# A graph and feature kernel on one core: node chunks loaded by SyncE two ahead, one more dense superblock beside the flag gathers, and 946 of the 1,000 output gathers in a loop on GpSimd

**Trace summary.** How to read it: one execution, slowest core, us unless ns; L and a number is a source line. 1 busy time by engine, 2 the same in 40 slices (tenths; PEclk the granted TensorE clock), 3 DMA queues, 4 the chain that set the end, 5 groups by cost and what they waited for, 6 DMA issues and landing times.

```text
span 3714.5 us, 66199 instructions
## 1 busy us (share of the span) xinstructions
PE 3321.5 (89%) x16014; PEld 1661.4 (45%) x16014; DVE 3151.9 (85%) x7109; ACT 2541.7 (68%) x5447; POOL 2756.9 (74%) x2005
## 2 busy tenths in 40 slices
PE   1278788995999999999999999999999999999990
PEld 0145453442445454444444444444444444444440
DVE  3777878995878788999999999999999999999980
ACT  2134446783767677778778778778778778777771
POOL 1167678877868585888888878787788778787876
PEclk9988889997999999999999999999999999999995
DMA  3243432222222222222222222222222222222211
GB/s 113 101 102 96 106 97 65 50 55 45 53 58 44 63 53 57 59 52 51 59 52 51 59 52 52 59 51 53 59 50 53 59 49 54 59 48 55 59 31 12
DMA packets 117246, 222.41 MB, mean 60 GB/s; under 512 B 83675, under 2 KB 89739, under 8 KB 100740
## 3 DMA queue, kind: packets, MB, share of 16 engines
q1 hardware_dynamic: 39655, 184.58, 14.5%
q0 software_dynamic: 69680, 19.34, 8.2%
q10 hardware_dynamic: 7780, 17.00, 1.8%
HBM read 205.55 MB, written 13.04 MB: 59 GB/s over the span
## 4 chain that ended last, share of the span: by engine, by line
POOL 57%; PE 18%; issue 15%; DMA 5%; DVE 2%; another core or an unknown queue 2%; ACT 0%; POOLq 0%; ACTq 0%; SPq 0%; DVEq 0%
POOL keys L545 37%; PE bank L807 9%; POOL sqj L545 6%; POOL gdst L545 6%; POOL yd_d L652 5%; PE bank L736 3%; DMA nodemem<-in_node 3%; POOL wide L545 2%; PE bank L751 2%; DMA cxp_d<-wide 1%; PE bank L781 1%; PE bank L787 1%; PE bank L739 1%; POOL nodemem L545 1%
## 5 line engine op out<-in xcount | busy, mean ns | idle before, releaser
L807 PE MATMUL bank<-wide,T 125*128 125x500 f16 x11620 | 2671.1, 377 | 96.5 <-DVE wide L1501 86.9
L1501 DVE TENSOR_SCALAR wide<-wide 125x1000 f16<-125x1000 f16 x5270 | 2282.2, 475 | 190.7 <-PE bank L807 178.8
L807 PEld LDWEIGHTS bank<-wide,T 125*128 125x128 f16 x11620 | 1112.6, 99 | 1482.9 <-issue 188.7
L545 POOL DMA_INDIRECT keys<-out_d,ends x1000 | 1378.4, 1378 | 346.5 <-issue 346.5
L958 ACT ACTIVATE wide<-dist,one 125x1000 f16<-125x1000 f16 x540 | 606.7, 1123 | 64.1 <-PE bank L807 33.6
L949 ACT ACTIVATE dist<-wide 125x1000 f16<-125x1000 f16 x540 | 553.7, 1025 | 64.5 <-DVE wide L1445 61.9
L545 POOL DMA_INDIRECT wide<-T_d,slot_cate x272 | 362.8, 1334 | 209.4 <-issue 158.3
L887 ACT ACTIVATE wide<-bank,sc_i 64x500 f32<-64x500 f32 x250 | 165.5, 669 | 336.5 <-PE bank L807 336.3
L906 ACT ACTIVATE wide<-wide,b,g 128x500 f32<-128x500 f32 x250 | 200.6, 802 | 152.5 <-DVE wide L1458 148.6
L545 POOL DMA_INDIRECT sqj<-dis_d,listmem x160 | 235.5, 1472 | 62.4 <-issue 60.0
L787 PEld LDWEIGHTS bank<-wm,wide 128*125 128x125 f32 x2000 | 260.8, 192 | 36.5 <-ACT wide L906 3.6
(11 more groups left out here) (221 smaller groups left out, 2186.3 us busy)
## 6 DMA issues: line engine op xcount, KB each, us to landing
wide<-cate_d SPq DMA_DIRECT2D x125, 1220.7 KB
keys<-out_d,ends POOLq DMA_INDIRECT x1000
nodemem<-in_node ACTq DMA_DIRECT2D x50, 312.5 KB, 3.8
wide<-cxp_d SPq DMA_DIRECT2D x750, 15.6 KB
cxp_d<-wide SPq DMA_DIRECT2D x3, 1953.1 KB
wide<-T_d,slot_cate POOLq DMA_INDIRECT x272, 5.1
wide<-in_cont SPq DMA_DIRECT2D x1, 3906.2 KB
u_d<-nodemem POOLq DMA_DIRECT2D x3, 976.6 KB, 6.1
```

Source lines behind the costliest of these rows:

```text
L545: G.indirect_dma_start(out=out, out_offset=None, in_=table, in_offset=bass.IndirectOffsetOnAxis(index, 0)).then_inc(done, 16)
L807: ins = mm(psA[q][b][:, 0:BLK], lhsT=T16[:, j, c, :], rhs=onehot[kt % RING][:, b * BLK:(b + 1) * BLK], start=kt == 0, stop=kt == count - 1 ...
L1501: made = V.tensor_scalar(onehot[kt % RING], cate_b[q][:, c, :], float(P * jj), None, ALU.is_equal)
```

**Starting point.**

| | us |
|---|---|
| time, median of 3 runs (lowest to highest) | 3714.64 (3708.25 to 3716.25) |
| the profiled execution's own time | 3716.37 |
| its span in the profile | 3714.5 |
| TensorE matmuls, busy | 3321.5 (89%) |
| VectorE, busy | 3151.9 (85%) |
| ScalarE, busy | 2541.7 (68%) |
| GpSimd, busy | 2756.9 (74%) |

**Task.**

```python
src, dst = edge_index[0], edge_index[1]
deg  = segment_sum(ones(E), dst, N)
dis  = where(deg > 0, rsqrt(max(deg, 1)), 0)
norm = dis[src] * dis[dst]
x = node_emb; out = x / 4
for _ in range(3):
    x = segment_sum(x[src] * norm[:, None], dst, N)
    out = out + x / 4
ce       = cate_table[cate_features.T] * (cate_features.T != 0)[..., None]
cate_emb = layer_norm(ce.reshape(E, 5 * D) @ Wc + bc)
cont_emb = layer_norm(batch_norm(cont_features.T) @ Wq + bq)
seq      = layer_norm(relu(concat([cate_emb, cont_emb], 1)) @ Wm + bm)
y        = concat([out[src], out[dst], seq], 1) @ Wf + bf
```

**Modification.** The loads of the node chunks move from ScalarE, at five points of a superblock, to SyncE's queue: two chunks ahead of the first superblock and then each as soon as its buffer's last reader is done. One plain superblock is added between the flags and the active list; the total stays 125. Of the 1,000 src gathers the first 54 stay as they were. The other 946 go through two buffers of 22 columns: 22 ahead of a loop, then 21 turns of 2 x 22. The indices are copied to a small tile (`take_slots`), since their place depends on the turn, and the gathered columns are copied from there to `ys` (`drain`), both by GpSimd.

```diff
+GS = 22
+GSL = 12
+GS_TURNS = 21
+GS_FIRST = COLS - (2 * GS_TURNS + 1) * GS
...
-    plan += [(1, [dict(cats=(0, 1), flags=True)]), (1, [dict()]), (1, [dict(scale=True)])] + [(1, [dict()])] * 7
+    plan += [(1, [dict(cats=(0, 1), flags=True)]), (1, [dict()]), (1, [dict(scale=True)])] + [(1, [dict()])] * 8
...
-AT_NODES_LOAD = (0, 1, 12, 20, 28)
...
+        slot_s = [sb(f"slot_src{h}", [P, GS], i32) for h in range(2)]
+        gs = [sb(f"gs{h}", [P, GS]) for h in range(2)]
...
+            def load_nodes(m):                      # SyncE
+                if m >= 2:
+                    sp.wait_ge(s_nfree[m % 2], m // 2 + PRIME)
+                sp.dma_start(nchunk[m % 2], node_emb[:, m * (NPAIR * P):(m + 1) * (NPAIR * P)].rearrange(
+                    "k (h p) -> k h p", p=P)).then_inc(s_nch[m % 2], 16)
...
             load_features(0, 0)
             load(1, 1)
+            for m in range(2):
+                load_nodes(m)
...
                 load(i + 1, 1 - q)
+                if project is not None:
+                    for m in range(len(AT_NODES) * project + 2, min(len(AT_NODES) * (project + 1) + 2, len(AT_NODES) * (RS_DEG - 1))):
+                        load_nodes(m)
...
-                for c in range(2 * ROUND, COLS):
+                for c in range(2 * ROUND, GS_FIRST):
                     gather(ys[:, c:c + 1], out_d[0], ends[:, 0, c:c + 1], s_sg[c % 2])
+                both_ends = ends[:, :, :].rearrange("p a c -> p (a c)")
+                def take_slots(h, at):
+                    G.tensor_copy(slot_s[h][:, :], both_ends[:, ds(at, GS)]).then_inc(s_slots_s[h], 1)
+                def gathers(h, t0, t1):
+                    for t in range(t0, t1):
+                        gather(gs[h][:, t:t + 1], out_d[0], slot_s[h][:, t:t + 1], s_gs[h])
+                def drain(h, at):
+                    G.tensor_copy(ys[:, ds(at, GS)], gs[h][:, :]).then_inc(s_gsfree[h], 1)
+                take_slots(1, GS_FIRST)
+                take_slots(0, GS_FIRST + GS)
+                pool.wait_ge(s_slots_s[1], 1)
+                gathers(1, 0, GS)
+                with pool.Fori(0, GS_TURNS) as r:
+                    for h in range(2):
+                        pool.wait_ge(s_slots_s[h], r + (1 + h))
+                        pool.sem_inc(s_own["pool"], 1)
+                        pool.wait_ge(s_gsfree[h], r + h)
+                        pool.sem_inc(s_own["pool"], 1)
+                        gathers(h, 0, GSL)
+                        pool.wait_ge(s_gs[1 - h], r * (16 * GS) + 16 * GS)
+                        pool.sem_inc(s_own["pool"], 1)
+                        drain(1 - h, r * (2 * GS) + (GS_FIRST + h * GS))
+                        take_slots(1 - h, r * (2 * GS) + (GS_FIRST + (2 + h) * GS))
+                        gathers(h, GSL, GS)
+                pool.wait_ge(s_gs[1], 16 * GS * (GS_TURNS + 1))
+                drain(1, GS_FIRST + 2 * GS_TURNS * GS)
                 for h in range(2):
+                    pool.wait_ge(s_slots_s[h], GS_TURNS + 1)
                     pool.wait_ge(s_dsc[h], rounds * (16 * TOP))
...
-            def load_nodes(project, r, s):          # ScalarE
-                buf, used = node_step(project, s)
-                act.wait_ge(s_nfree[buf], used + PRIME)
-                act.sem_inc(s_own["act"], 1)
-                act.dma_start(nchunk[buf], node_emb[:, ds(r * (len(AT_NODES) * NPAIR * P) + s * (NPAIR * P), NPAIR * P)].rearrange(
-                    "k (h p) -> k h p", p=P)).then_inc(s_nch[buf], 16)
...
-                    if project is not None and kt in AT_NODES_LOAD:
-                        load_nodes(project, graph[1], AT_NODES_LOAD.index(kt))
...
                 for h in range(2):                  # VectorE, at the end
-                    dve.wait_ge(s_sg[h], 16 * COLS // 2)
+                    dve.wait_ge(s_sg[h], 16 * GS_FIRST // 2)
+                    dve.wait_ge(s_gsfree[h], GS_TURNS + h)
```

More of the change, by code:

```diff
@@ L358, in rec_kernel @@
         s_sg = [sem("s_gathered0"), sem("s_gathered1")]
+        s_gs = [sem(f"s_turn_gathered{h}") for h in range(2)]
+        s_slots_s, s_gsfree = [sem(f"s_slots_ready{h}") for h in range(2)], [sem(f"s_turn_taken{h}") for h in range(2)]
         s_dis, s_disst, s_merged = sem("dis_ready"), sem("dis_stored"), sem("lists_merged")
```

**Effect.** The kernel now needs 0.73% less time.

The changed kernel takes 3685.54 us (median of 5 runs, 3677.87 to 3693.76) against 3714.64 us; the ratio is 0.9927, 95% interval 0.9917 to 0.9938. The profiled execution took 3683.9 us, with a span of 3682.1.

The account below looks back on a forecast made before the run. GpSimd sets the end, as VectorE's last step waits 70.6 us for it. 3715 - 40 (node loads) + 0 (superblock) + 12 (loop) = 3687, another 4 off for the last gathers: 3683 us, range 3640 to 3725.

Parts of the forecast that it names:

- the node loads: Superblocks ahead of the degrees: with chunks two ahead, TensorE's ten waits, 41.8 us, should go; -40 us.
- the added superblock: Between flags and active list: fills most of VectorE's 39.0 us wait for the flags; about 0 us at the end.
- the loop: Src gathers: long gaps -40 us, 43 halves +47 us, the end +5 us; as a whole +12 us.
- everything behind gains the waits in full: After the node chunk waits: flags and output gathers follow them, -40 us.
- GpSimd makes these flags and takes as long as before: Flag stage: the added superblock only shortens the dense stream, which has slack; about 0 us at the end.
- a loop is fetched once: Gathers: straight code's long gaps of about 3.8 us, some 45 us, nearly all vanish in a loop; -40 us.
- 1.1 us for each half of a turn: Loop of src gathers: 43 halves, each with two copies, three waits and register arithmetic; +47 us.
- The way to slower that was named: Loop: each jump back costs a fetch of about 3.8 us, 80 us not saved, near 3763; slower 0.12.
- the 5 us for the end: End of the kernel: the last gathers must land and be copied before the load of `yd`; +5 us.
- The 4 us for more gathers beside an idle VectorE: Last gathers: more run beside an idle VectorE, at 1.20 instead of 1.31 us; another 4 us off.

**Why the prediction was right in its sum and wrong in its terms.**

The sum was 3683 us and the kernel took 3685.54. That it came so near is luck: the node loads gave 13 us less than their price, the added superblock cost 11 us that were priced at nothing, and the loop came out 22 us better.

**The main cause: the early node loads.** The prediction gave 40 us for the ten waits of TensorE for a node chunk, 41.8 us in all. The mechanism was right: with the loads on SyncE alone the kernel took 3686.95 us against 3713.87, 26.9 us less, and no wait for a chunk is left. The size was off by a third. The step that missed is that everything behind gains the waits in full. A superblock fell from 36.1 us to 32.7 in the changed kernel's trace, 3.4 us where 4.2 were waited, and the first of the ten came 5.5 us later than before. That late start goes with the clock: from 215 to 230 us TensorE was busy all the time and was granted 0.54 of full speed, near the lower of its two levels (1.2 of 2.4 GHz), where it had been granted 1.00 before. With fewer table rows gathered it was granted 1.00 there too, and the first copy came 9.0 us earlier than in the changed kernel. A longer wait of VectorE for a load of category rows (8.9 us instead of 5.8) stood in both, so it does not explain the late start. Why the clock fell is not shown: from 205 to 215 us TensorE was busy 7.6 us in the changed kernel, 7.9 with fewer table rows and 10.0 before. From 240 to 525 us, most of the ten superblocks, the clock rose instead, from 0.85 to 0.93, and the matmuls of the category products took 398 ns instead of 412; so part of the gain is that matmuls ran faster, in a stretch where TensorE no longer waited for chunks. The Trainium skill, "Trainium Architecture — The Big Picture", section "What this means for kernel authors", says that TensorE runs at 1.2 or 2.4 GHz depending on recent activity; these rows agree.

What limits these superblocks next is not shown by a test of its own. Gathering 15 instead of 20 table-row tiles per superblock left the spacing at 33.7 us, so it is not GpSimd's gathering. VectorE and TensorE were busy for 87% and 86% of the stretch in the changed kernel, which makes them the next to look at.

**The added superblock was priced at 0 and cost 10.7 us.** Alone it took the kernel to 3724.52 us. The step "GpSimd makes these flags and takes as long as before" failed. With the superblock the flag gathers' busy time rose from 235.5 to 240.4 us and the gaps among them from 60.0 to 65.6, and the stage of the dst gathers grew from 286.2 to 290.3 us. The prediction had itself noted that a gather takes longer beside a busy VectorE (1.31 us against 1.20, for the end of the kernel), and did not apply it here, where the superblock fills VectorE's idle time. The busy time fits that: the flag gathers took 1.51 us each on average beside the working dense stream and 1.20 beside the waiting one. The gaps have another reason: VectorE was idle in the one that grew most, from 3.2 to 9.4 us. That gap ends 1.0 us after the gather ahead of it has landed, and this gather took 9.6 us to land instead of 3.4, beside a load of category rows that comes with the added superblock. That reading comes from the traces; no run moved the load alone. Why the dst gathers took longer is not known, since VectorE was as busy there as before. The Trainium skill, "DMA: Bandwidth & Descriptors", section "SWDGE vs HWDGE vs iDMA", says that GpSimd writes the descriptor rings in the same SBUF state from which VectorE locks it out in its 2-port mode; 1.51 us against 1.20 would fit that, but no run here varied VectorE's mode, and TensorE and ScalarE stood still along with VectorE. The dense stream did end earlier, as predicted, and that was worth nothing: VectorE's last wait grew from 70.6 to 101.5 us with the superblock alone.

**The loop was priced at +12 us and gave -9.6.** Alone it took the kernel to 3704.30 us. The saving in it was right in size and wrong in reason. Some 42 us of long gaps (up to 4.4 us, against the ordinary 0.30) were to go because a loop is fetched once. They went: but written out in straight code, with the same copies and waits, the kernel took 3684.76 us and had no long gap either. And the kernel before, with a wait for landed gathers added once in every 22 and these 22 counting on one semaphore, took 3677.06 us, 36.1 less, with no gap over 0.3 us. So neither the loop nor the copies are needed to remove the gaps: the periodic wait, or the order of semaphores that comes with it, does. The cost was the other miss: 1.1 us for each half of a turn. The stage from the first to the last src gather took 1976.9 us in the changed kernel against 1959.2 with the waits alone, 18 us more instead of 47. The copies of 22 columns (0.19 to 0.64 us each) were busy for 28.0 us in that stage, and the two of a half take the place of a gap: from one gather to the next 0.8 us pass instead of 0.30, so a half costs 0.5 us and not 1.1. The way to slower that was named, a fetch of 3.8 us at each jump back, did not come: GpSimd was idle in front of the 946 gathers for 282.9 us with the loop and for 283.0 us with it written out. Of the two small terms, the 5 us for the end came out as 2.2 (15.8 us before from the last gather to the end, 18.0 after). The 4 us for more gathers beside an idle VectorE were too many: its last wait grew by 12.7 us, room for some 8 gathers, and at 1.20 us instead of the mean of 1.38 these save 1.4 us, an estimate.

The three parts alone sum to -26.9 + 10.7 - 9.6 = -25.8 us, and the whole gave -29.1. The 3 us between them are less than the runs of one kernel differ, so nothing shows that the parts act on each other.

**What stays open.** Why a wait for landed gathers prevents the gaps. The traces do tell what GpSimd does in them. In the kernel before they come 38 gathers apart or a multiple of it among the src gathers, 39 apart among the flag gathers. Each of the 20 src gaps of 0.7 us or more ends 0.96 us after the last landing on the semaphore on which the next gather counts, and each of the four flag gaps 1.0 us after the last landing of all. So about every 38 gathers GpSimd waits for landings that no line of the kernel names. What makes it do so, and whether the written wait or the grouping of the semaphores spares it, no run tells. Left open as well are what limits superblocks 1 to 10 now, why TensorE's clock fell ahead of the first copy, and why the loop alone gave 9.6 us in the median of its runs where its src stage was 17.8 us shorter in the profile.

**What to carry to other kernels.**

A prediction whose total fits may still have its terms wrong; run each part alone before believing the account, since here one of three parts made the kernel slower and the two others hid it. In a long run of indirect DMAs from GpSimd look for gaps above the ordinary one, and try a cheap wait for DMAs that have long landed before any rebuilding: the few lines that add it beat the whole change, 3677.06 against 3685.54 us. Look also at when the DMA ahead of such a gap landed. Filling the idle time of an engine that isn't on the path need not be free: here GpSimd's gathers, which were on it, took longer beside the added work, and a load moved in beside them.

**What the runs showed of the hardware.**

- Indirect gathers of 125 elements from GpSimd, issued without any wait, showed gaps of up to 4.4 us, 38 gathers or a multiple of it apart, where the ordinary gap is 0.30. With a wait for landed gathers in every 22, which then count on one semaphore, they were gone (idle time in front of 1,000 gathers 346.5 us before, 304.8 after).
- These gaps end 0.96 to 1.02 us after a landing: in the flag gathers the last gap was 3.2 us where the gather ahead of it landed in 3.4 us, and 9.4 us where it took 9.6, with VectorE idle both times.
- A flag gather took 1.51 us on average while the dense stream worked and 1.20 us while it waited.
- A GpSimd loop of 21 turns with 44 gathers in its body left as much idle time in front of its gathers as straight code did, 282.9 against 283.0 us.
- TensorE's granted clock from 240 to 525 us was 0.85 with the waits for node chunks and 0.89 to 0.93 in the four kernels without them.
